# A recommendation tower on one core: ten small tables by matmul instead of eight, and a new order of steps around them

### What is the reference?

```python
combined = concatenate([dense[:, None, :], e], axis=1)        # 512 x 27 x 128
interactions = einsum('bfd,bgd->bfg', combined, combined)[:, iu, ju]
h = concatenate([dense, interactions, dense], axis=1)         # 512 x 607
h = maximum(h @ W_top1 + b_top1, 0)                           # 512 x 512
h = maximum(h @ W_top2 + b_top2, 0)                           # 512 x 256
y = h @ W_top3                                                # 512 x 1
```

### What does the change do?

- **Ten hot tables.** Two tables of 1250 rows join the hot ones, with 10 parts each. The work goes by 12 steps of at most 8 parts (`STEPS`): a table of 10 is a step of 2 and a step of 8. 84 parts instead of 64, of which ACT makes 10 one-hots and DVE 74. 16 tables are gathered, in 64 gathers and no rest; the last unit is turned and placed in two pieces (`last_rows_in`), the last of one gather.
- **The low part.** ACT copies the high part to PSUM in pieces of at most 512 (`bank_high`), two steps ahead, and DVE subtracts from there (`low_pieces`).
- **Dense features.** They come transposed from the host, by one DMA into `whole_t`, and, for layer 1, by five small DMAs per tile from SP (`join_dense`) into rows of `pairs` that hold no product (`FREE_ROWS`). Their two weights go in the same rows of `w_pairs` and `w_again`; ACT copies the second to PSUM and DVE adds it. The dense matmul of layer 1 is gone, and a fold also waits for the join.
- **Table results.** ACT copies the first 256 samples straight to `features_t` and the other 256 to `whole_t`; the ring holds 4 blocks.
- **Turns.** PE writes a unit's transposes into PSUM in the order sample, table, that is, with a stride of 16 numbers; ACT then copies runs of 16.
- **Products.** One matmul takes two samples (59 x 56 columns) on two groups of 64 PE columns. The last block is two pieces of 32 samples.
- **Order.** The ids come in two pieces, the first for one tile. PE first multiplies `ident` with itself (`WARM`). ACT now evicts two quadrants and DVE two, and the order of products, turns and layers is written out anew, with layers behind products.

Cut to its core:

```diff
-HOT = (1, 7, 13, 16, 19, 21, 23, 25)
-HOT_PARTS = 8
+HOT = (0, 2, 1, 7, 13, 16, 19, 21, 23, 25)
+HOT_PARTS = (10, 10, 8, 8, 8, 8, 8, 8, 8, 8)
+
+STEPS = ((0, 8, 2), (0, 0, 8), (1, 8, 2), (1, 0, 8)) + tuple((n, 0, 8) for n in range(2, len(HOT)))
+STEP_PARTS = 8
 GATHERED = tuple(i for i in range(TABLES) if i not in HOT)
...
+RING = 4
+
+TURN_EARLY = {5 + u: u for u in range(7)}
+EARLY = len(TURN_EARLY)
+
+WARM = (4, 4, 4, 2)
+
...
+FREE_ROWS = ((27, 5, 0, 4), (59, 5, 0, 4), (91, 5, 0, 3), (123, 3, 0, 3), (64, 64, 3, 1))
...
+    whole = [(n * BLOCK, BLOCK) for n in range(7)]
+    return whole + [(7 * BLOCK, UNIT), (7 * BLOCK + UNIT, UNIT)]
...
+        gram_ps = psum("gram_ps", [P, 2, quads, 2 * SLOTS])
...
+            return (0,) if n == 7 else (0, 1)
...
+        banks = [layer1_ps[:, :], layer2_ps[:, :], gram_ps[:, 0, quads // 2:, :].rearrange("p q c -> p (q c)")]
...
+                    if n == 1:
+                        sp.dma_start(ids_sb[:, 2:, :], ids[:, 2:, :]).then_inc(ids_in, 16)
+                    if n == 2:
+                        sp.dma_start(whole_t[:, 0, :], dense_t).then_inc(dense_in, 16)
...
+                    for row, rows, part, parts in FREE_ROWS:
+                        sp.dma_start(pairs[row:row + rows, t % 2, 0, part:part + parts, :],
+                                     dense_t[at:at + rows * parts, t * P:(t + 1) * P].rearrange("(r i) b -> r i b", i=parts)
+                                     ).then_inc(dense_joined[t], 16)
...
+                    sp.wait_ge(layer1_done, (t + 1) * n1)
+                    join_dense(t + 2)
...
-                    pool.indirect_dma_start(rest_rows[:, n, :], None, gathered_tables,
-                                            bass.IndirectOffsetOnAxis(ap=row_at[:, n, GATHERS - 1:GATHERS], axis=0)
-                                            ).then_inc(rest_in[n], 16)
+                            pool.indirect_dma_start(rows[:, UNITS_PER_TILE * t + h, m, :], None, gathered_tables,
+                                                    bass.IndirectOffsetOnAxis(ap=row_at[:, t, at:at + 1], axis=0)
+                                                    ).then_inc(last_rows_in if t == tiles - 1 and at == GATHERS - 1
+                                                               else rows_in[UNITS_PER_TILE * t + h], 16)
...
+                    act.copy(unit_columns(u), turned_unit(u)).then_inc(placed, 1)
...
+                def bank_high(n):
+                    for at, (step, c, count) in enumerate(banked):
+                        if step == n:
+                            if at >= 3:
+
+                                act.wait_ge(lo_made, at - 2)
+                            act.wait_ge(hi_made, n + 1)
+                            nc.scalar.activation(banks[at % 3][:, 0:count * dim], table_hi[:, n % 3, columns_of(c, count)].bitcast(F32),
+                                                 ACT.Copy).then_inc(hi_banked, 1)
...
+                    of = STEPS[n][0]
+                    act.wait_ge(step_used, n + 1)
+                    for first, end in ((0, BLOCK), (BLOCK, RING * BLOCK)) if of == n_hot - 1 else ((0, RING * BLOCK),):
+                        act.copy(features_t[:, first:end, 1 + of], hot_bank(of)[:, first:end]).then_inc(first_placed, 1)
+                    nc.scalar.activation(whole_t[:, 1 + of, RING * BLOCK:], hot_bank(of)[:, RING * BLOCK:], ACT.Copy).then_inc(whole_made, 1)
...
+                    for i in parts:
+                        if i < 2:
+
+                            act.wait_ge(lo_made, len(banked))
+                        else:
+
+                            act.wait_ge(w_summed, i - 1)
+                        nc.scalar.activation(weight_banks[i % 2], w_again_sb[:, i, :], ACT.Copy).then_inc(w_banked, 1)
 
...
+                for n in range(2, n_steps):
...
+                    if n + 1 < n_steps and STEPS[n + 1][2] == STEP_PARTS:
+
+                        distance_part(n + 1)
+                    if n + 2 < n_steps:
+                        bank_high(n + 2)
+                    if n == n_steps - 1:
+                        bank_weights((0, 1))
+                    if n - 1 in TURN_EARLY:
+                        place_unit(TURN_EARLY[n - 1])
+                    if n == n_steps - 1:
+                        bank_weights((2, 3))
+                copy_whole(n_steps - 1)
+                place_unit(TURN_EARLY[n_steps - 1])
+                place_unit(7)
...
+                pairs_of_act(5, (0,))
+                place_unit(12)
+                place_unit(13)
+                pairs_of_act(5, (1,))
+                layer2_relu(1, layer2_at)
+                pairs_of_act(6, (0,))
+                place_unit(14)
+                pairs_of_act(6, (1,))
+                results(1, layer3_at)
+                pairs_of_act(7, (0,))
...
+                def low_pieces(n, pieces):
+
+                    for at in [at for at, (step, c, count) in enumerate(banked) if step == n][pieces]:
+                        step, c, count = banked[at]
+                        own = columns_of(c, count)
+                        dve.wait_ge(hi_banked, at + 1)
                         nc.vector.tensor_tensor(table_lo[:, n % 3, own], table_sb[:, n % table_ring, own],
-                                                table_hi[:, n % 3, own].bitcast(F32), ALU.subtract).then_inc(lo_made, 1)
...
+                    nc.vector.tensor_tensor(w_pairs_sb[:, n, :], w_pairs_sb[:, n, :], weight_banks[n % 2], ALU.add).then_inc(w_summed, 1)
...
+                    dve.wait_ge(dense_joined[first // P], 16 * len(FREE_ROWS))
...
+                        out = turned_unit(u)[:, :, m * TOGETHER:(m + 1) * TOGETHER].rearrange("p b s -> p s b")
+                        last = nc.tensor.transpose(out, rows[:, u, m, :], ident[:, :])
...
+                    for q in range(size // 4):
+                        for h in range(2):
+
+                            b = ring_at(of) + first % BLOCK + q * 4 + 2 * h
+                            last = nc.tensor.matmul(gram_ps[64 * h:64 * h + SLOTS + FEATURES, n % 2, q, 0:4 * COLUMNS],
+                                                    flat_features[:, b * SLOTS:b * SLOTS + SLOTS + FEATURES],
+                                                    features_t[:, b:b + 2, 0:2 * COLUMNS], start=True, stop=True)
...
-                def layer1_dense(t, m, at):
-                    nc.tensor.matmul(at[m], w_dense_sum[:, m * P:(m + 1) * P], whole_t[:, 0, t * P:(t + 1) * P], start=True, stop=False)
-
...
+                pe.wait_ge(ident_made, 1)
+                for copies in WARM:
+                    idents = ident[:, :].rearrange("p (o c) -> p o c", o=1).broadcast_to([P, copies, P])
+                    nc.tensor.matmul(turn_ps[:, 1, 0:copies * P], ident[:, :], idents, start=True, stop=True)
...
+                turn_unit(7)
+                products(0)
+                products(1)
+                turn_unit(8)
+                products(2)
+                turn_unit(9)
+                pe.wait_ge(w_summed, PAIR_PARTS)
+                layer1(0, (0, 1, 2, 3))
+                products(3)
+                turn_unit(10)
+                layer2(0, layer2_at)
+                products(4)
+                layer1(1, (0, 1))
+                turn_unit(11)
+                layer3(0, layer3_at, n2, 0)
+                layer1(1, (2, 3))
+                products(5)
+                turn_unit(12)
+                layer2(1, layer2_at, (0,))
+                turn_unit(13)
+                layer2(1, layer2_at, (1,))
+                products(6)
+                turn_unit(14)
+                layer3(1, layer3_at, 2 * n2, 0)
+                layer1(2, (0,))
+                products(7)
+                layer1(2, (1, 2))
+                turn_last_unit()
+                layer1(2, (3,))
+                products(8)
+                layer2(2, layer2_at)
```

More of the change, by code:

```diff
@@ L54, in pair_places, with dense_places, pieces, pieces_through @@
                     yield 32 * k + g, i, None, False
[L57 to L66 removed]
+FREE_ROWS = ((27, 5, 0, 4), (59, 5, 0, 4), (91, 5, 0, 3), (123, 3, 0, 3), (64, 64, 3, 1))
+def dense_places():
+    return [(p, i) for row, rows, part, parts in FREE_ROWS for p in range(row, row + rows) for i in range(part, part + parts)]
+def pieces():
+    whole = [(n * BLOCK, BLOCK) for n in range(7)]
+    return whole + [(7 * BLOCK, UNIT), (7 * BLOCK + UNIT, UNIT)]
+PIECES = pieces()
+def pieces_through(sample):
+    return sum(first + count <= sample for first, count in PIECES)
+def dlrm_program(nc, ids, gathered_tables, hot_ids, hot_tables, dense_t, w_pairs, w_again, w2, columns, late_rows, y):
+    dim, batch = dense_t.shape
     P = 128
@@ L270, in _ @@
                 high_part(1)
[L271 to L278 removed]
+                bank_high(1)
@@ L370, in _ @@
[L370 to L378 removed]
+                    if n == 0 and c == 1:
+                        low_pieces(0, first_piece)
@@ L382, in pairs_of_dve @@
                     dve.wait_ge(gram_done, n + 1)
```

(10 more changed lines are left out.)

535 lines of the change are left out of this document (281 added, 254 removed).

### What did one profiled run look like?

One profiled execution on the slowest core, in us unless ns is written; L12 is line 12 of the kernel. 1 busy time (PEld: TensorE's weight loads), 2 busy tenths in 40 slices (PEclk: granted clock), 3 DMA queues, 4 the chain that ended last, 5 costly groups with the idle time before them and its releaser, 6 DMA issues.

```text
span 127.9 us, 3489 instructions
## 1 busy us (share of the span) xinstructions
PE 91.5 (72%) x1468; PEld 75.9 (59%) x1468; DVE 77.2 (60%) x178; ACT 70.7 (55%) x131; POOL 78.2 (61%) x79
## 2 busy tenths in 40 slices
PE   0006899998988799764840898795685957295994
PEld 0003677785855687652740798775675837295991
DVE  0386965878785786199999409639496294180001
ACT  1236928999998997468431308346173362173332
POOL 2378888888888888777787777787878740000000
PEclk9999999999999999998599559999999999859999
DMA  4899997599102121122212122121212120000000
GB/s 93 254 348 415 412 386 219 144 413 380 46 27 64 33 54 41 46 67 50 58 46 56 46 62 62 46 66 42 60 47 62 46 62 8 0 0 5 0 0 0
DMA packets 6533, 13.64 MB, mean 107 GB/s; under 512 B 1907, under 2 KB 2934, under 8 KB 6390
## 3 DMA queue, kind: packets, MB, share of 16 engines
q1 hardware_dynamic: 3254, 7.91, 17.1%
q0 software_dynamic: 2304, 4.72, 13.6%
q10 hardware_dynamic: 960, 0.79, 2.2%
HBM read 13.42 MB, written 0.00 MB: 105 GB/s over the span
## 4 chain that ended last, share of the span: by engine, by line
POOL 59%; issue 19%; PE 13%; DMA 5%; ACT 1%; POOLq 1%; DVE 0%
POOL rows L218 53%; POOL rest_rows L221 6%; PE layer_ps L458 4%; DMA ids_sb<-in_ids 3%; DMA rest_rows<-in_gathered_tables,row_at 2%; PE layer_ps L466 2%; PE turn_ps L458 1%; PE layer_ps L453 1%; PE gram_ps L447 1%; POOLq L183 1%; ACT hidden_t L301 1%; PE rest_ps L458 1%; PE gram_ps L532 1%; PE layer_ps L532 1%; PE gram_ps L473 0%
## 5 line engine op out<-in xcount | busy, mean ns | idle before, releaser
L218 POOL DMA_INDIRECT rows<-in_gathered_tables,row_at x64 | 68.8, 1075 | 23.0 <-issue 19.2
L385 DVE COPY pairs<-gram_ps 27x128 f32<-27x128 f32 (+1 forms) x92 | 32.9, 358 | 20.4 <-PE gram_ps L447 19.2
L488 PE MATMUL gram_ps<-one_hot,table_hi 128*128 128x512 f32 x64 | 28.3, 442 | 13.8 <-DVE one_hot L366 11.3
L490 PE MATMUL gram_ps<-one_hot,table_lo 128*128 128x512 f32 x64 | 27.0, 421 | 0.0
L488 PEld LDWEIGHTS gram_ps<-one_hot,table_hi 128*128 128x128 f32 x64 | 13.1, 205 | 19.2 <-DVE table_lo L356 10.4
L237 ACT COPY features_t<-turn_ps 128x512 f32<-128x512 f32 x16 | 17.0, 1063 | 9.7 <-PE turn_ps L416 9.6
L366 DVE TENSOR_SCALAR one_hot<-hot_ids_sb,row_ids 128x512 fp32r<-128x512 int32 x48 | 20.7, 486 | 2.4 <-PE gram_ps L490 2.4
L292 ACT COPY pairs<-gram_ps 27x128 f32<-27x128 f32 (+1 forms) x36 | 12.5, 348 | 16.1 <-PE gram_ps L447 15.8
L447 PE MATMUL gram_ps<-features_t 128*27 128x28 f32 x1024 | 13.8, 203 | 5.7 <-issue 4.3
L447 PEld LDWEIGHTS gram_ps<-features_t 128*27 128x27 f32 x1024 | 12.0, 113 | 8.2 <-issue 7.7
L458 PE MATMUL layer_ps<-pairs,w_pairs_sb 128*128 128x128 f32 x104 | 15.9, 302 | 1.4 <-DVE pairs L395 1.4
(11 more groups left out here) (47 smaller groups left out, 66.0 us busy)
## 6 DMA issues: line engine op xcount, KB each, us to landing
table_sb<-in_hot_tables SPq DMA_DIRECT2D x7, 512.0 KB, 7.4
hot_ids_sb<-in_hot_ids SPq DMA_DIRECT2D x8, 256.0 KB, 7.0
rows<-in_gathered_tables,row_at POOLq DMA_INDIRECT x64, 2.8
w_pairs_sb<-in_w_pairs SPq DMA_DIRECT2D x1, 1024.0 KB, 7.7
table_sb<-in_hot_tables ACTq DMA_DIRECT2D x1, 512.0 KB, 3.7
w_dense_sb<-in_w_dense SPq DMA_DIRECT2D x1, 512.0 KB, 5.0
w_sb<-in_w SPq DMA_DIRECT2D x1, 512.0 KB, 8.5
dense_rows<-in_dense ACTq DMA_DIRECT2D x1, 256.0 KB, 6.8
```

Of the source, the lines that this page charges most:

```text
L218: pool.indirect_dma_start(rows[:, 2 * n + h, m, :], None, gathered_tables, bass.IndirectOffsetOnAxis(ap=row_at[:, n, at:at + 1], axis=0)). ...
L385: last = nc.vector.tensor_copy(*pair_block(n, j, k))
L488: nc.tensor.matmul(hot_bank(n), table_hi[:, n % 3, c * dim:(c + 1) * dim], one_hot[:, i % ring, :], start=(c == 0), stop=False)
L490: nc.tensor.matmul(hot_bank(n), table_lo[:, n % 3, c * dim:(c + 1) * dim], one_hot[:, i % ring, :], start=False, stop=(c == HOT_PARTS - 1) ...
```

### How long did it take before?

| what | value |
|---|---|
| median of 3 runs | 129.56 us (128.38 to 129.61) |
| the profiled execution: its own time | 129.68 us |
| its span (first to last instruction) | 127.9 us |
| mean granted PE clock | 0.947 |
| busy PE, PEld, DVE, ACT, POOL | 91.5, 75.9, 77.2, 70.7, 78.2 us |
| read from memory | 13.42 MB |

### Did it help?

New time over old: 0.8384, so faster.

The changed kernel took 108.55 us, the median of 4 runs (107.79 to 110.48), beside 129.06 for the kernel before on the same chip: 0.8384 of it, 95% interval 0.8317 to 0.8451. Ratios are of the quicker executions of each kernel, so they differ a little from the quotient of the medians; the traced execution is not among them. In a later run, unaltered, it took 109.07 (6 runs, 107.39 to 110.02), ratio 0.8416 (0.8333 to 0.8498). Forecast: 108.8. The profiled execution has a span of 107.7, forecast 107.0, and took 110.48, so 2.8 lie around the span in place of 1.8. The spans of the twelve executions of the unaltered kernel run from 105.5 to 109.9, so a difference of one or two us between two traces proves nothing by itself.

The account below looks back on a forecast made before the run. Gathers, slowed by VectorE, were taken to bound the kernel before; after the change, engines: one-hot phase to 58.0, then 49.0, a span of 107.0, plus 1.8 around it, 108.8 us. Range 102 to 117, 8 in 10.

Parts of the forecast that it names:

- Last gather at 89.5: POOL's gathers: start 5.2, 63 steps of 1.25 (78.8) and 5.5 of disturbance; rows at 92.0.
- rival 2: The subtraction from PSUM still delays gathers: rows at 99.1, time 113.7 us; chance 0.08.
- The phase ends at 58.0: One-hot phase: first table through at 17.0, then 41.0 us of steps, four at ScalarE's 4.76.
- (a): After the one-hot phase: first columns copied, products, hand-over, evictions of two blocks and two folds, together 9.5 us.
- (b): Then TensorE in program order: layer 1 of two tiles, products 3 to 5, layer 2, two turns, layer 3: 15.8 us.
- (c): Then evictions of block 5 to the last half block, with placings, folds and features: 15.2 us.
- (d): From the last layer 1 to the end, as in the kernel before: 8.5 us.
- Gathers are hidden by 2.2 us: Near the end: rows allow block 8's eviction from 93.7, and the engines' path comes to it at 95.9.
- gathers set the end: Kernel before: one chain of POOL gathers, last rows landing at 105.7, sets the end, and VectorE slows them.
- Rival 1: Engines are quicker and gathers set the end again: 106.6 us, down to 101.2 with undisturbed gathers; chance 0.24.
- Rival 3: Transposes writing PSUM with a stride of 16 cost 1.2 us more per unit: 118.3 us; chance 0.13.
- Rival 4: TensorE's clock sits at its lower level from 58 on, adding 22.7 us: 131.5 us; chance 0.05.

Follow-up runs that it names:

- experiment 1: Changed kernel with the low parts subtracted from SBUF again and no ScalarE copies of the high part to PSUM: 117.05 us, ratio 0.9118.
- experiment 10: Kernel before with only the subtraction from PSUM, ScalarE copying each high part to a PSUM bank: 131.05 us, ratio 1.0199.
- experiment 2: Changed kernel without the warm-up matmuls of `ident`: 109.36 us, ratio 0.851.
- experiment 5: Changed kernel with only TensorE's program order from products(6) on altered, unit 14's turn coming later: 109.8 us, ratio 0.8414.
- experiment 3: Changed kernel with POOL's first gather held until VectorE's first one-hot: 113.25 us, ratio 0.8838.
- experiment 4: Changed kernel without unit 0's four gathers, its rows loaded from fixed places: 110.24 us; with those loads two steps later, 108.79 us.
- experiment 6: Changed kernel with products of one sample per matmul again, 64 matmuls per block in place of 32: 117.8 us, ratio 0.8926.
- experiment 8: Changed kernel with product evictions one quarter on ScalarE and three on VectorE again, last piece in halves: 117.81 us, ratio 0.9151.
- experiment 9: Changed kernel with a fifth matmul per part of layer 1 again: 110.84 us, ratio 0.8621.
- experiment 7: Changed kernel with a one-column matmul added behind each pair of samples in the products: 218.04 us, ratio 1.698.

### Why was the prediction right, and where it was not?

The time came out as forecast, 108.55 for 108.8, by a path that differs in two places whose errors cancel. That the two agree so closely is luck: single executions of the changed kernel took 107.39 to 112.08.

**The gathers.** "Last gather at 89.5": 89.87. The start was mis-sized (5.2, measured 3.67), as was the disturbance (5.5; measured 89.87 - 3.67 - 78.8 = 7.4, of which the single gather of 2.43 makes 1.5). Of the 33 gathers that start before 50 us, 26 take 1.05 to 1.28, and of the 30 after 52 only two; so something in the one-hot phase lengthens most of them a little, and the prediction's reading that many beside one-hots keep their 0.94 does not hold for the changed kernel. What made the one of 2.43 is not known. That the subtraction's 5.7 go was right, shown by experiments 1 and 10; rival 2 is out.

**The one-hot phase.** "The phase ends at 58.0": 54.8. The first table was through at 14.45, not 17.0: the clock stayed up, though TensorE waited between parts. Without the warm-up it was low from the first matmul (experiment 2); with it, it fell at 10.90 in one trace all the same (experiment 5). This is most of the 3.2: from there to the end of the phase it took 40.35, forecast 41.0. The bound named, ScalarE at 4.76 a step, was wrong. ScalarE's step is 4.37: the placing goes at a pitch of 0.50 (taken 0.6), the bank copies 1.03 (1.06), the two halves of the result 0.74 (0.9). TensorE's, taken as 3.7 + 0.4, is 4.11 and sets the pace; ScalarE loses 0.26 a step on it, from a lead, and that, with ScalarE's 0.69 for a table's landing, reaches TensorE only as the 0.22 at 47.82. VectorE's step, taken as 4.4, is 4.0.

**From there to the end.** (a) 54.8 to 64.44 is 9.6, forecast 9.5, with the evictions at 6.04 for two blocks and the products at 3.73/2 = 1.87 a block, as taken (the bounds of 0.9 and 3.0 had no row behind them). (b) 64.44 to 81.11 is 16.7, forecast 15.8: a part of layer 1 is 0.935 rather than 0.9, and the hand-overs add up. (c) 81.11 to 99.10 is 18.0, forecast 15.2; TensorE's two waits for rows, 2.65, lie in it. (d) 99.10 to 107.7 is 8.6, forecast 8.5. The sum is 52.9 in place of 49.0.

**The step that failed** is "Gathers are hidden by 2.2 us". I compared the last rows, at 92.0, with the eviction of the last block, and took 2.5 us for their landing, as at the end of the earlier trace rows. In the changed kernel the last gather started when forecast, but the turn that waits for its rows began 94.17 - 89.87 = 4.30 later. The three gathers before it landed in 2.4 to 2.6; why the last took longer no run shows. Nor does the eviction of block 8 follow these rows at once: in TensorE's program order a part of layer 1 stands between their turn and the products of block 8, and unit 14's turn stands ahead of layer 3, a part of layer 1 and two pieces' products. TensorE stood 1.90 and 0.75 for rows, and experiments 3 and 4 show that this reaches the end of the traced execution. A quicker phase (3.2) and these waits with the longer (b) (3.9 more in all) make the 0.7 by which the span missed. Had the phase ended at 58.0, the rows would have been there, as in experiment 2 with 57.2: the sum of engine times alone, 49.0, was nearly right, 49.65 by experiment 4.

**The diagnosis of before** was right in what the chain shows and too strong in "gathers set the end": by the estimate of experiment 10 the engines' chain was only some 4 us behind. What the change gained lies therefore in that chain, 72.1 to 49.65 of engines alone from the first products. Of these 22 us, experiments 6, 8 and 9 put back some 6.6 (by the ratios), 5.9 (by the spans) and 3.4 (from the first products); they overlap, and what the order of the steps and two tables fewer to turn are worth was not tried alone.

**What was hidden.** The dense features' joins on SP's queue delayed no fold: each fold follows the later engine's evictions at once. The table loads were not all hidden: ScalarE waited for them 1.33, 2.04 and 0.69, before 6.06, 12.40 and 44.48. The last gather apart was not undone by itself. "An instruction-fetch gap may recur; with half the product records it is in the range, not the sum" held, but undersold the part: without the pairs, 9.8 us of gaps in one trace.

**The other rivals.** Rival 1 came half true: gathers hold the end of the traced execution, and two of its cheaper terms (full clock, low copies) came with it. Rival 3 is dead: a turn into strided PSUM takes 0.60 as in the earlier trace rows. Rival 4 did not occur: granted clock 1.00 from 55 to the end. In altered kernels its mechanism did, in part (experiments 5, 6 and 8).

### What carries over to other kernels?

A chain of waits names what ended last, not how far behind the next chain is: undo one link on the kernel as it is (experiment 10) before planning around it. Where transfers feed an engine in program order, hold each unit's landing against its own place in that order, and see what else stands behind it. An engine without a gap is not yet the bound: compare its step with those of the engines beside it, and free it once (experiment 1). And try fewer, larger instructions for the same columns: pairing samples changed no array time, and the 9.8 us of gaps were gone.

### What was not expected of the hardware?

TensorE ran the same products at the same 1.85 us per block with either shape, but stood up to 2.77 us at a time when they came as 128 records in place of 64. A one-column matmul between matmuls of two column groups made a pair cost 0.37 in place of 0.058; why is open. And in that run TensorE's clock fell although it was busy without a break, here in windows of experiment 7:

```profile
54.80:59.40 4.60, 4.60 (x53) 3.41 (x52) 0.00 (x0) 1.47 (x4) 3.68 (x4) 1.00 0.24 61
60.00:84.00 24.00, 24.00 (x196) 17.32 (x194) 2.84 (x8) 2.76 (x8) 18.21 (x20) 0.50 0.20 54
```

After a stretch at 1.00 it was granted 0.50, the lower of its two levels, from 60 to 84, busy all the while: a busy engine in this profile is not one that keeps its clock. The first piece of the ids (16 KB) landed in 2.4 us, where all of them (40.5 KB) took 3.89.
